# A fused recurrence and top-2 expert kernel: expert rows scattered to their tokens, x added by accumulating transfers, chunks summed in and after the block loop

**Profile.** How to read it: one execution, slowest core, us unless ns; L and a number is a source line. 1 busy time by engine, 2 the same in 40 slices (tenths; PEclk the granted TensorE clock), 3 DMA queues, 4 the chain that set the end, 5 groups by cost and what they waited for, 6 DMA issues and landing times.

```text
span 379.3 us, 6731 instructions
## 1 busy us (share of the span) xinstructions
PE 236.2 (62%) x1632; PEld 207.3 (55%) x1633; DVE 247.8 (65%) x868; ACT 207.3 (55%) x513; POOL 184.9 (49%) x201
## 2 busy tenths in 40 slices
PE   0434555855515897898979797977969797520000
PEld 0323232432205897897879797977959696520000
DVE  3665658368883676789969997999887969600000
ACT  5333543668393686687758686867566656500000
POOL 8267776767740000000000000688888878788780
PEclk9999978667575899999999999999898879955555
DMA  6812443412953657789668866997989877331310
GB/s 173 262 52 96 127 120 112 116 44 86 217 181 114 221 183 279 244 280 326 214 219 288 286 232 222 326 317 277 332 270 295 314 225 241 106 91 35 97 41 28
DMA packets 57896, 72.90 MB, mean 192 GB/s; under 512 B 12272, under 2 KB 44816, under 8 KB 57872
## 3 DMA queue, kind: packets, MB, share of 16 engines
q1 hardware_dynamic: 51776, 59.95, 47.3%
q0 software_dynamic: 5376, 12.66, 11.4%
q10 hardware_dynamic: 720, 0.02, 0.1%
HBM read 18.88 MB, written 12.67 MB: 83 GB/s over the span
## 4 chain that ended last, share of the span: by engine, by line
POOL 28%; PE 21%; DVE 16%; issue 14%; ACT 10%; SPq 7%; DMA 2%; DVEq 0%; POOLq 0%; ACTq 0%
POOL gx L535 9%; POOL xnT L535 8%; POOL mult L544 8%; PE bank L1071 4%; PE bank L1128 4%; PE bank L1130 3%; PE bank L1129 3%; PE bank L1080 3%; PE bank L1043 2%; SPq L355 2%; POOL decay L530 1%; DVE wt L852 1%; POOL out L547 1%; DVE gx L880 1%; DVE zl L988 1%
## 5 line engine op out<-in xcount | busy, mean ns | idle before, releaser
L510 POOL DMA_INDIRECT slot_rows<-rows,posu x64 | 64.9, 1015 | 29.3 <-issue 18.0
L535 POOL DMA_INDIRECT gx<-expert_rows,posu x32 | 36.4, 1138 | 72.6 <-SPq L413 63.1
L1128 PE MATMUL bank<-xh,w 128*128 128x256 f32 x156 | 49.9, 320 | 18.3 <-DVE xl L984 16.2
L1173 PE MATMUL bank<-w3t,sh 128*128 x156 | 42.6, 339 | 13.1 <-issue 7.7
L1128 PE MATMUL bank<-zh,wgs 128*128 128x256 f32 x156 | 48.6, 311 | 2.4 <-DVE zl L988 1.8
L674 ACT ACTIVATE rows<-bank,bst 128x256 f32<-128x256 f32 x78 | 32.8, 471 | 30.6 <-PE bank L1130 25.9
L1130 PE MATMUL bank<-xl,w 128*128 128x256 f32 x156 | 46.3, 297 | 0.0
L1129 PE MATMUL bank<-xh,w 128*128 128x256 f32 x156 | 46.3, 296 | 0.0
L662 ACT ACTIVATE rows<-bank,bst 128x256 f32<-128x256 f32 x78 | 32.9, 475 | 22.6 <-PE bank L1130 22.3
L1130 PE MATMUL bank<-zl,wgs 128*128 128x256 f32 x156 | 45.2, 290 | 0.0
L1129 PE MATMUL bank<-zh,wgs 128*128 128x256 f32 x156 | 45.2, 290 | 0.0
(11 more groups left out here) (169 smaller groups left out, 660.6 us busy)
## 6 DMA issues: line engine op xcount, KB each, us to landing
w<-wt SPq DMA_DIRECT2D x39, 512.0 KB, 3.3
wgs<-wt SPq DMA_DIRECT2D x39, 512.0 KB
rows<-slot_rows SPq DMA_DIRECT2D x39, 130.0 KB, 3.2
expert_rows<-rows SPq DMA_DIRECT2D x39, 128.0 KB, 3.1
mult<-L_ffn_w SPq DMA_DIRECT2D x24, 128.0 KB, 2.9
rows<-L_attn_x SPq DMA_DIRECT2D x8, 256.0 KB, 5.7
mult<-L_ffn_wg SPq DMA_DIRECT2D x8, 256.0 KB, 3.4
decay<-L_attn_x POOLq DMA_DIRECT2D x8, 256.0 KB, 3.9
```

Source lines behind the costliest of these rows:

```text
L510: g.indirect_dma_start(out=slots_dram, in_=rows[:, c, :], in_offset=None, out_offset=bass.IndirectOffsetOnAxis(ap=posu[:, c, k:k + 1], axi ...
L535: g.indirect_dma_start(out=freed(of, n)[:, c * P:(c + 1) * P].bitcast(I32), out_offset=None, in_=ys_dram, in_offset=bass.IndirectOffsetOnA ...
L1128: t.matmul(dst, w_hi, hi, start=start, stop=False)
L1173: t.matmul(both.rearrange("p (q c) -> p q c", q=2), sh[:, k, slots], w3t[:, 2 * k:2 * k + 2, bass.ds(e, P)], start=k == 0, stop=False)
```

**Timings so far.**

| | before |
|---|---|
| time, median of 3 runs (lowest, highest) | 380.17 us (376.93, 381.82) |
| the profiled execution: time, span | 381.0 us, 379.3 us |
| PE, VectorE busy | 62%, 65% of the span |
| ScalarE, GpSimd busy | 55%, 49% |
| mean granted TensorE clock | 0.852 |
| DMA moved | 72.90 MB, mean 192 GB/s |
| the chain that ended last, by engine | GpSimd 28%, PE 21%, VectorE 16%, issue 14%, ScalarE 10% |

**Computes.**

```python
x = L0_attn_x                                   # (4, 1024, 128)
xn = _layernorm(x, axis=-1)
# recurrence: block-diagonal gates, cumprod of a with clips
gate_x = sigmoid(block_diag_linear(xn, ig_w, ig_b))
gate_a = sigmoid(block_diag_linear(xn, ag_w, ag_b))
log_a = -8.0 * gate_a * softplus(a_param)
normed = xn * gate_x * sqrt(clip(1.0 - exp(2.0 * log_a), 1e-07))
p_prefix = clip(shifted cumprod(exp(log_a)), 1e-07)
h = p_prefix * cumsum(normed / p_prefix, axis=1)
# experts: E = 8, DFF = 256, TOPK = 2
topv, topi = top_k(xn @ gate_w + gate_b, 2)
probs = softmax(topv)
for e in range(E):
    we = sum(probs * (topi == e), axis=-1)
    z = (xn @ w1[e] + b1[e]) * (xn @ w2[e] + b2[e])
    y = silu(z @ wg[e] + bg[e]) @ w3[e] + b3[e]
    ffn = ffn + we[..., None] * y
return x + h + ffn
```

**Change tried.** Each dispatched row carries two more values, the place of its token among the result rows for either choice. VectorE computes the destination of each row of a block with one more small operation, and GpSimd scatters the block's results straight to the token rows in DRAM; rows that belong to no token go out of bounds and are dropped. SyncE no longer stores blocks; it fetches both result rows of a chunk in one plain transfer each: chunks 0 to 3 in the last steps of the loop, chunks 4 to 7 when all blocks with tokens are scattered. x is added to `mult` by DMAs that accumulate. VectorE adds the fetched rows, for chunks 0 to 3 in the loop, for 4 to 7 behind it, and SyncE stores the chunks. The search for each chunk's last block is replaced by a count of real blocks. The clip scans and input products of VectorE are cut in quarters, and weight splits, gates, transposes and logits of the first stage change their order.

```diff
-EXTRA = 2
+EXTRA = 4
+YROWS = TOPK * TOK
+NOWHERE = 4 * TOK
+EARLY = 4
+SETTLED = 23
...
-GATES = ((), (), (0, 1), (2, 3), (4, 5), (6,), (7,), ())
+GATES = ((), (), (0, 1), (2, 3), (4,), (5,), (6, 7), ())
+SPLITS = ((0,), (1, 2), (3,), (4,), (5,), (6,), (7,), ())
...
-        ys_dram = nc.dram_tensor("expert_rows", (SLOTS + BLK, P), I32).ap()
+        ys_dram = nc.dram_tensor("expert_rows", (YROWS, P), F32).ap()
...
+        def freed(of, n):
+
+            return of[:, 4 * n * P + n // 2:4 * n * P + n // 2 + CT * P]
...
-            def keep(at):
-                i = at.slot(-3, RING)
-                to = sp.snap(going[(at.u - 5) % BODY], min_val=0, max_val=SLOTS)
-                sp.wait_ge(s_y, at.plus(-2))
-                sp.dma_start(rows_at(ys_dram, to), y[:, i, :, :].bitcast(I32)).then_inc(s_yst[i], 16)
+            def fetch(n):
+
+                sp.wait_ge(s_h, (n + 1) * CT + 1)
+                yr = ys_dram.rearrange("(k c p) h -> p k c h", k=TOPK, p=P)
+                for k, of in enumerate((gx, xnT)):
+                    sp.dma_start(freed(of, n).rearrange("p (c h) -> p c h", h=P), yr[:, k, n * CT:(n + 1) * CT, :]).then_inc(s_back[n], 16)
 
             def bring(at):
 
@@ -407,16 +407,13 @@
                     bring_first(at, 1)
                 if at.has(0):
                     bring_second(at)
-                if at.has(-4):
-                    i = at.slot(-4, RING)
-                    sp.wait_ge(s_yst[i], at.quarter(-4) * 16 + 16)
-                    sp.sem_inc(s_stored, 1)
-                if at.has(-3):
-                    keep(at)
+                if at.static and 0 <= at.plus(0) - LOOPED < EARLY:
+                    if at.plus(0) == LOOPED:
+                        for i in range(RING):
+                            sp.wait_ge(s_scat[i], 16 * HALVES * ((SETTLED + RING - 1 - i) // RING))
+                    fetch(at.plus(0) - LOOPED)
                 if at.u % BODY == 1:
                     load_coming(at)
...
-            sp.reg_load(going[6:], base_row[0:1, 0:2])
-            steps(sp, bring, range(0, FIRST), range(LOOPED, NBLK + 4))
+            steps(sp, bring, range(0, FIRST), range(LOOPED, NBLK))
+
+            orr = out.rearrange("b (c p) h -> p (b c) h", p=P)
+            acc = mult[:].rearrange("p (c h) -> p c h", h=P)
+
+            def give(n):
+                sp.wait_ge(s_sum, n + 1)
+                sp.dma_start(orr[:, n * CT:(n + 1) * CT, :], acc[:, n * CT:(n + 1) * CT, :]).then_inc(s_out, 16)
+
+            sp.wait_ge(s_until, 1)
+            for n in range(2):
+                give(n)
+            for i in range(RING):
+                sp.wait_ge(s_scat[i], sp.value_load(until[0:1, i:i + 1], min_val=16 * HALVES * 8, max_val=16 * HALVES * 10))
+                sp.sem_inc(s_done, 1)
+            for n in range(EARLY, CHUNKS):
+                fetch(n)
+            for n in range(2, CHUNKS):
+                give(n)
+            sp.wait_ge(s_out, 16 * CHUNKS)
...
+            own.mark(g.memset(rows[:, :, P + 1:P + 2], float(TOK // 2)))
+            own.mark(g.iota(rows[:, :, P + 2:P + 3], [[P, NC], [1, 1]], base=TOK, channel_multiplier=1, allow_small_or_imprecise_dtypes=True))
+            own.mark(g.iota(left[:], [[-1, RING]], base=RING - 1, channel_multiplier=0, allow_small_or_imprecise_dtypes=True))
...
-            pool.wait_ge(s_until, 1)
-            done = [pool.value_load(until[0:1, n:n + 1], min_val=1, max_val=NBLK) for n in range(CHUNKS)]
-
-            def freed(of, n):
-
-                r = n if n < 2 else n - 2
-                return of[:, 4 * r * P + r // 2:4 * r * P + r // 2 + CT * P]
-
-            def fetch(n):
-                if n < 2:
+            acc = mult[:].rearrange("p (c h) -> p c h", h=P)
+            for j in range(NBLK):
+                at = At(j // BODY, j % BODY)
+                pool.wait_ge(s_y, j + 1)
+                for h in range(HALVES):
+                    g.indirect_dma_start(out=ys_dram, in_=y[:, at.slot(0, RING), h, :], in_offset=None,
+                                         out_offset=bass.IndirectOffsetOnAxis(ap=idx[:, at.slot(0, BODY), h:h + 1], axis=0),
+                                         bounds_check=YROWS - 1, oob_is_err=False)\
+                        .then_inc(s_scat[at.slot(0, RING)], 16)
+                n, after = divmod(j - FIRST - 2, CT)
+                if after == 0 and n >= 1:
+                    n -= 1
                     pool.wait_ge(s_h, (n + 1) * CT + 1)
-                g.dma_start(freed(decay, n).rearrange("p (c h) -> p c h", h=P), xr[:, n * CT:(n + 1) * CT, :]).then_inc(s_sumx[n], 16)
-                pool.wait_ge(s_stored, done[n])
-                pool.sem_inc(s_chunk, 1)
-                for k, of in enumerate((gx, xnT)):
-                    for c in range(CT):
-                        g.indirect_dma_start(out=freed(of, n)[:, c * P:(c + 1) * P].bitcast(I32), out_offset=None, in_=ys_dram,
-                                             in_offset=bass.IndirectOffsetOnAxis(ap=posu[:, n * CT + c, k:k + 1], axis=0))\
-                            .then_inc((s_sum0, s_sum1)[k][n], 16)
-
-            def give(n):
-                whole = mult[:, n * CT * P:(n + 1) * CT * P]
-                pool.wait_ge(s_h, (n + 1) * CT + 1)
-                for of, landed, count_of in ((decay, s_sumx[n], 16), (gx, s_sum0[n], 16 * CT), (xnT, s_sum1[n], 16 * CT)):
-                    pool.wait_ge(landed, count_of)
-                    own.mark(g.tensor_tensor(whole, whole, freed(of, n), ALU.add))
-                    own.sync()
-                part = slice(n * CT, (n + 1) * CT)
-                g.dma_start(orr[:, part, :], whole.rearrange("p (c h) -> p c h", h=P)).then_inc(s_out[n], 16)
-
-            for n in range(CHUNKS + 1):
-                if n < CHUNKS:
-                    fetch(n)
-                if n >= 1:
-                    give(n - 1)
-            for n in range(CHUNKS):
-                pool.wait_ge(s_out[n], 16)
+                    part = slice(n * CT, (n + 1) * CT)
+                    g.dma_start(acc[:, part, :], xr[:, part, :], accum_op=ALU.add).then_inc(s_xadd[n], 16)
+            n = CHUNKS - 1
+            pool.wait_ge(s_h, NC + 1)
+            g.dma_start(acc[:, n * CT:, :], xr[:, n * CT:, :], accum_op=ALU.add).then_inc(s_xadd[n], 16)
...
+                for e in SPLITS[g]:
+                    split(e)
                 for n in ((3, 4), (5, 6), (7,))[g] if g < 3 else ():
                     deviation(n)
-                if g + 2 < CHUNKS:
-                    normalise(g + 2)
-                    to_xnT(g + 2)
-                if g < CHUNKS - 1:
-                    split(g)
-                if g == CHUNKS - 2:
-                    split(CHUNKS - 1)
                 if g == 1:
                     eng.wait_ge(s_bT, 1)
                     eng.wait_ge(s_bclear, 2)
@@ -635,6 +631,9 @@
                     eng.wait_ge(s_half, 1)
                 for q in GATES[g]:
                     gates(q)
+                if g + 2 < CHUNKS:
+                    normalise(g + 2)
+                    to_xnT(g + 2)
...
-                        eng.wait_ge(s_yst[at.slot(-6, RING)], at.quarter(-6) * 16 + 16)
+                        eng.wait_ge(s_scat[at.slot(-6, RING)], at.quarter(-6) * (16 * HALVES) + 16 * HALVES)
...
             def last_blocks():
 
-                own.mark(v.tensor_scalar(lastr[:], count[:, 1:, :], -1.0, None, ALU.add))
-                own.sync()
-                own.mark(v.tensor_scalar(lastr[:], lastr[:], BLK.bit_length() - 1, None, ALU.arith_shift_right))
-                own.sync()
-                own.mark(v.tensor_copy(lastb[:], lastr[:]))
-                own.sync()
-                for n in range(0, CHUNKS, 2):
-                    both = (P, 2, NEW, E)
-                    own.mark(v.tensor_tensor(lastp[:], lastb[:, n:n + 2, :].unsqueeze(2).broadcast_to(both),
-                                             at_block[:].unsqueeze(1).broadcast_to(both), ALU.is_equal))
-                    own.sync()
-                    own.mark(v.tensor_tensor(lastp[:], lastp[:], at_place[:].unsqueeze(1).broadcast_to(both), ALU.mult))
-                    own.sync()
-                    own.mark(v.tensor_reduce(untilf[:, n:n + 2], lastp[:].rearrange("p g i e -> p g (i e)"), axis=AX.X, op=ALU.max))
-                    own.sync()
-                v.tensor_copy(until[:], untilf[0:1, :]).then_inc(s_until, 1)
+                own.mark(v.tensor_scalar(quarters[:], left[:], queued[0:1, len(UPDATES):len(UPDATES) + 1], None, ALU.add))
+                own.sync()
+                own.mark(v.tensor_scalar(quarters[:], quarters[:], RING.bit_length() - 1, None, ALU.arith_shift_right))
+                own.sync()
+                v.tensor_scalar(until[:], quarters[:], float(16 * HALVES), None, ALU.mult).then_inc(s_until, 1)
...
             for g in range(CHUNKS):
                 route(g)
+                if g == CHUNKS - 1:
+                    gated(3)
```

(123 more changed lines are left out.)

17 lines of the change are left out of this document (1 added, 16 removed).

**Estimate beforehand.** GpSimd's gathers and sums bound the end; afterwards the block loop would. Loop end 335.5 - 12 + 6 + 4 - 1 = 332.5 us, plus 16.5 to 17 behind it, gave 349 us, range 338 to 361.

**Outcome.** New time over old: 0.822, so faster.

The changed kernel takes 312.25 us (median of 4 runs, 310.68 to 314.96) against 381.0 us before (376.93 to 382.04): the ratio is 0.822, with a 95% interval of 0.813 to 0.831. The profiled execution spans 311.6 us against 379.3 us.

What follows compares the result with a forecast made beforehand.

Steps and rivals of the forecast that it cites:

- the dropped search for last blocks: Ahead of the block loop: removing this VectorE search gives back 1 us.
- The tail: Behind the last block: last scatters, accumulation of x, two adds, store with closing, together 16.5 to 17 us.
- the accumulating load of x: Behind the loop: the last accumulation of x takes 0.8 us to issue and 3.9 us to land.
- store and closing: At the end of the span, behind the last two adds: 8 to 9 us.
- The loop: Block loop: VectorE finishes the last block at 332.5 us instead of 335.5, counting the 1 us from ahead of it.
- 12 back from GpSimd's adds: In the loop: about two VectorE delays for each of four to five chunks vanish, so 12 us come back.
- 10 lost to new work of VectorE: In the loop: a small operation in each of 39 blocks adds 6 us, early adds another 4.
- The eight early adds of result rows: VectorE adds like the 0.68 us `sl`: 5 us in total, of which 4 count in the loop.
- the rival with 390 us: In the loop: 78 scatters delay VectorE, 1.3 us for half of them, 50 us more; chance of slower 0.03.

**Why the prediction was wrong.**

The kernel became 69 us faster (381.0 to 312.25 us), and 31 had been forecast (349 us, 338 to 361). It lies outside the range because two of three stages were forecast to stay nearly as they were. The gain has three parts: the new order of the first stage (17 to 21 us, shown by putting it in and out alone), GpSimd's work off the end (27 us, of which leaving out its sums alone gives all), and a shorter loop (20 us, its cause found only in part).

1. **The first stage, 20 us, was forecast as 1.** For all that changes ahead of the block loop the prediction had one term, the dropped search for last blocks; it put the new order of routing, gates and weight splits at nothing, without a reason. This is the largest miss. Put back alone, the old order made the changed kernel take 333.1 us instead of 312.25; alone in the kernel before, the new order gave 363.9 us instead of 381.4. In the old order the next chunk's logits stood behind the gate matmuls (4.95 us in one chunk) and the turn behind normalising, so that TensorE and VectorE took turns; over the whole stage TensorE waited 54.7 us before and 38.3 after. Moving only the logits back behind the gates cost 6.1 us; the remaining 12 belong to the rest of the order and were not parted. The reading that failed was where to look: the sum was built from the end and the loop alone, though 114 of the 379 us lay ahead of the loop and much of the diff acts there. The Trainium skill, "Perfetto Trace Analysis", section "Optimization Strategy", says that a kernel can have several regimes, in which the most contended engine differs, and that the gaps are to be looked for inside the regime of interest. This trace agrees: ahead of the loop GpSimd and VectorE are the busiest (75 and 74 of 114 us), in the loop TensorE is (185 of 221), and behind it only GpSimd works.

2. **The tail, 27 us, came out as forecast, in part by luck.** That the end would hang on the loop and no longer on GpSimd was right. The length was forecast as 16.5 to 17 us behind the last block and measured 16.7, against 43.8 before, but its terms were not as forecast. The sum held no fetch of the last result rows, and the last one takes 8.8 us to land; the accumulating load of x takes 7.3 us and not 3.9, and runs beside the fetches; store and closing take 3.5 us and not 8 to 9. From the end of the loop to the last two adds 11.8 us passed where 6.7 were forecast, and the 5 us too many for store and closing cancel it. That GpSimd's sums set the end is shown by the run that only left out its three adds for each chunk: it took 351.1 us, and its tail was 16.6 us. GpSimd could start gathering its eight chunks only at 238 us; with the adds it stored one every 15.5 to 18.2 us and had three to store when the loop ended, without them one every 11.7 to 13.2 us and two to store.

3. **The loop, 15 to 20 us, was forecast as 2 in sum:** 12 back from GpSimd's adds, 10 lost to new work of VectorE. (The loop takes 221.1 us before and 200.9 after. With the new order of the first stage in both it is 216.1 and 200.9, with the old order in both 221.1 and 202.8.) Both terms were mis-sized.
   - The delays beside GpSimd's adds are real (`decay` 669 ns in the mean beside them, 280 without) and as large as forecast: with the adds left out VectorE is busy 11.4 us less. But the loop then ended 2.7 us earlier, not 12, and its last blocks, beside which the adds run, took 1.6 to 5.5 us less. A step waits in turn for TensorE, ScalarE and VectorE, so most of the delay must have fallen into waits; durations of one engine were summed as if it alone set the step.
   - The new work costs next to nothing as far as it was tried: with the destination operation issued twice in each block the kernel took 312.67 us against 312.25. The eight early adds of result rows were not tried alone.
   - What the loop did gain, the prediction had no term for. Cutting the scans and products in quarters gives 1.3 to 1.6 us in each step that held a whole scan and 4.5 us up to block 24 (113.2 us, and 117.7 with whole scans). The four steps in which TensorE loads its registers went from 26.1 to 20.2 us. That part goes with the return path, for it is there with the old first stage too (19.9 us); its cause is open. SyncE's dropped register load alone is not it: with that put back the kernel took 312.3 us. About 2 us to the first block's end go with the new first stage, behind which the loop starts at a granted clock of 0.90 and not 0.68.

4. **That 78 scatters would slow VectorE as the adds did**, the rival with 390 us, did not happen, as the prediction held: the split of the activations (`sl`) takes 0.68 to 0.69 us, and `decay` 0.28 in the mean, while GpSimd is busy half of the time. The Trainium skill, "SBUF — State Buffer", section "Who interferes with whom", says that a VectorE operation with two inputs in SBUF contends with a GpSimd instruction that reads SBUF and not with one that only writes it. The first half agrees: `decay`, an operation on two SBUF tiles, took 1.62 us beside a GpSimd add of two SBUF tiles. Beside scatters it kept its 0.29, but no run here shows what a scatter's issue reads.

5. **The search for last blocks was priced at 1 us.** In the kernel before it is not in the chain of waits: with the old order kept and the search dropped the loop starts at 112.4 us against 114.4, less than the 3.3 us by which equal first stages differ. It runs 6.6 us, and with the new order of the first stage alone, the search still in, the loop starts at 98.1 us against 94.0 and the chain runs through it. So its price hangs on the stage around it.

**What to carry to other kernels.**

Cut the span into its stages and price the change in each one, by the chain of waits through that stage; lines that "only change the order" can be worth as much as the new algorithm. Put a long matmul that nobody waits for yet behind the short one that starts another engine's work. An operation's added or saved time is worth its full length only if its engine ends the step's wait: here 39 operations of 0.15 us cost nothing that shows, and 11 us of measured delay were worth at most 5.5. A sum that comes out right is no proof of its terms: the end of this kernel did, with one term missing and one 5 us too large.

**What the runs showed of the hardware.**

- An accumulating DMA of 256 KB into SBUF took 7.3 us from issue to landing, the plain load of the same x 3.9 us in the kernel before; the loads beside them differ too, so the whole difference need not be the accumulation's.
- TensorE waited 2.1 us before the matmul behind its register load in one kernel and 0.5 us in another with the same load; an extra eight-register load of SyncE did not bring the long wait back. TensorE's load itself took 3.0 to 4.4 us where it started 1.0 to 1.9 us ahead of SyncE's load of the experts' registers, and 1.9 to 2.7 us where it started 1.2 to 2.6 us behind it. The fifth load of each kernel, which has no such load beside it, took 2.3 to 3.4 us, so the cause is open.
- GpSimd's three adds of 128x512 fp32 took 1.1 to 1.6 us each, and leaving them out brought its stores closer together by 2.5 to 5.5 us.
- From the loop's start to the first block's end it took 19.2 to 19.5 us at a mean granted clock of 0.68 and 16.6 to 17.6 us at 0.80 to 0.90. In the one kernel with 0.73 it took 18.7 us.
